# DLRM tower: group products to features by a trip through memory, layer 1 half a step later, layers 2 and 3 a step later

## The chip, the cores and the metric

The kernel runs on one core of one Trainium2 chip. Times are device microseconds (us) of one execution. The kernel before took 403.7 us in the median of three runs (402.6 to 404.81).

## What is computed

For each of 2048 samples, 26 rows of 128 numbers are fetched from 26 tables by index. The features are the products of every pair among those rows, and of every row with the sample's dense vector; the dense vector itself enters twice. Three layers follow.

```
e = stack([tbl_f[ids[:, f]] for f in range(26)], axis=1)      # 2048 x 26 x 128
sd = einsum('bfd,bd->bf', e, dense)
pairs = einsum('bfd,bgd->bfg', e, e)[:, iu, ju]               # iu < ju: 325 pairs
h = concatenate([dense, sd, pairs, dense], axis=1)            # 607 columns
h = maximum(h @ W_top1 + b_top1, 0)                           # 512
h = maximum(h @ W_top2 + b_top2, 0)                           # 256
y = h @ W_top3                                                # 1
```

## The kernel before, in words

Eight steps of 256 samples (HALF; `half(k, first)`), each of two tiles of 128 (t = 0, 1). In a step:

- **Gathers (GpSimd, line 303).** 18 tables are gathered by 18 indirect transfers a tile into `emb[:, t]`, one slot a tile. GpSimd goes through all tiles in order; a tile's gathers wait for `index_ready[t]`, which VectorE gives in `stage_next` once TensorE has turned the slot's earlier tile.
- **Lookups (TensorE, line 333).** The eight tables of 1000 rows lie in SBUF, split in a high and a low part. VectorE compares the indices with row numbers (`one_hot`, line 756, 8 comparisons of 125x256 a table) into one of three buffers (UNITS = 3), and 16 matrix products pick the rows (`hot(k, n)`). Of a step's eight one-hot tables three are made ahead, in the step before (`one_hot_ahead`), the other five during the lookups (`one_hot_again`), each when lookup n - 3 is done. ScalarE copies the result into `embT` (`hot_out`).
- **Turns (line 353).** The gathered rows are transposed in five groups of 4, 4, 4, 4 and 2 tables (`turn`), and copied into `embT` by ScalarE, for t = 1 in turn with VectorE (`turn_copy`). `turn(k, t)` waits for all 18 gathers of the tile.
- **Group products (line 373).** `gram(k, t)` multiplies four samples' rows at a time with themselves (64 products a tile, eight banks, four of them in PSUM at a time). VectorE and ScalarE drain the wanted parts into `dots` (`dots_out`).
- **Products to features.** `dots` holds, on 104 partitions, row against column for 64 groups of four samples. The features must stand on the partitions. Step k does this for step q = k - 1: 13 transposes (`back`, line 401) between the lookups, copied by ScalarE into `pairs` (`back_out`), then 12 more (`pair`, lines 415, 421, 423), from which ScalarE takes `pairs_hi` and VectorE `pairs_lo`.
- **Layers for q = k - 1.** `layer1(q, m)`, four parts of twelve products, between the turns of tile 0; `layer2` between those of tile 1; `layer3` behind `gram(k, 1)`. Each takes high and low parts of data and weights: ScalarE makes `h1` and `h1_hi`, VectorE `h1_lo` (`h1_lo_out`).

The order of each engine's work is written out by hand. All transfers but the gathers come from SP's queue in one order: the casts of the indices (line 216, 640 and 384 KB a step), and the dense rows (line 220). The last step's products go through an end phase of their own, with transposes, on all banks. These lines carry the waits between the steps:

```
def one_hot_again(k, n):
    dve.wait_ge(hot_done, NH * k + n - UNITS + 1)
    one_hot(n)
...
    if first == 0:
        pe.wait_ge(gathered[t], 16 * NG * (k + 1))
```

Of the kernel before, what the change touches and what calls it, by code (L numbers as in the profile page):

```python
# [27 lines left out]
GPH = HALF // SPG  # L28
# [36 lines left out]
BACK, PAIR, LAYER1, LAYER2, LAYER3, USES = 0, 4, 6, 8, 9, 10  # L65
DRAINS = "aaaa" "vv" "aa" "a" "v"
# [21 lines left out]
def build(nc, ids_tiles, ids_hot, dense_t, tables, w1_dense, w1_pairs, b1, w2, b2, w3, y):  # L88
# [4 lines left out]
    with ctx:  # L93
# [20 lines left out]
        pairs = pairs_all[:, 0:SPG * POS].rearrange("p (s f) -> p s f", s=SPG)  # L114
        pairs_hi, pairs_lo = sb("pairs_hi", [128, FCH, HALF], f32r), sb("pairs_lo", [128, FCH, HALF], f32r)
# [35 lines left out]
        gathered = [sem(f"gathered{t}") for t in range(2)]  # L151
# [10 lines left out]
        pairs_hi_ready = sem("pairs_hi_ready")  # L162
# [48 lines left out]
        def _(sp):  # L211
# [56 lines left out]

            def load_next(k):

                sp.wait_ge(onehot_ready, NH * (k + 1))
                load_cast(1, k + 1)
                sp.wait_ge(dense_split, k + 1)
                load_dense(k + 1)
                sp.wait_ge(onehot_ready, NH * (k + 1) + UNITS)
                load_cast(0, k + 2)
# [6 lines left out]
            sp.wait_ge(s_cast[0], 16 * (NHALF + 2))  # L283
# [5 lines left out]
        def _(pool):  # L289
# [6 lines left out]
            def gather(k, t):  # L296
                if k is not None:
                    pool.wait_ge(index_ready[t], k)
                else:
                    pool.wait_ge(s_index, 16)  # L300
                pool.nop(nofuse=True)
                for n, table in enumerate(GATHERED):
                    pool.indirect_dma_start(  # L303
                        emb[:, t, n * D:(n + 1) * D], None, tables[table],
                        bass.IndirectOffsetOnAxis(index[:, t, table:table + 1], 0)).then_inc(gathered[t], 16)
# [9 lines left out]
        def _(pe):  # L315
# [76 lines left out]
            def back(q, i):  # L392

                if i == 0:
                    pe.wait_ge(dots_v, 2 * GB * (q + 1))
                    pe.wait_ge(dots_a, 2 * GB * (q + 1))
                back_into(misc_bank(q, BACK + i), i).then_inc(misc_full, 1)

# [6 lines left out]

            def pair(q, i):

                if i == 0:
                    misc_drained(q, PAIR)
                pair_into(misc_bank(q, PAIR + i), i).then_inc(misc_full, 1)  # L410
# [39 lines left out]
            def layer1(q, m):  # L450

                if m == 0:
                    misc_drained(q, LAYER1)
# [32 lines left out]
            def half(k, first):  # L486
                q = None if first else k - 1
                for n in range(4):
                    hot(k, n, first)
                    if not first:  # L490
                        back(q, n)
                parts = (0, 2), (2, 4), (4, GR)
                if first:
                    for n in range(4, NH):
                        hot(k, n, first)
                        if n - 4 < len(parts):
                            turn(k, 0, *parts[n - 4], opening=True)
                else:
                    hot(k, 4, first)
                    pair(q, 0)  # L500
                    pair(q, 1)
                    for n in range(5, NH):
                        hot(k, n, first)
                    for m in range(M1):
                        if m < len(parts):
                            turn(k, 0, *parts[m])
                        layer1(q, m)
                gram(k, 0)
                turn(k, 1, 0, 2)
                if not first:  # L510
                    layer2(q, 0, 0, M1)
                turn(k, 1, 2, 4)
                if not first:
                    layer2(q, 1, 0, 1)
                turn(k, 1, 4, GR)
                if not first:
                    layer2(q, 1, 1, M1)
                gram(k, 1)
                if not first:
# [3 lines left out]
            half(0, True)  # L523
            pe.wait_ge(s_consts, 48)
            for k in range(1, NHALF):
                half(k, False)
# [46 lines left out]
        def back_out(eng, copy, q, i):  # L573

            misc_wait(eng, q, i)
            pairs_from(copy, misc_ps[i % 2], i).then_inc(misc_v if DRAINS[i] == "v" else misc_a, 1)

# [12 lines left out]
        def pair_bank(i, ps=None):  # L590

            ps = ps or misc_ps[(PAIR + i) % 2]
# [7 lines left out]
        def _(act):  # L600
# [20 lines left out]
            def dots_out(k, t, between={}):  # L621
                for b in range(GB):
# [36 lines left out]
            def half(k, first):  # L659
                q = None if first else k - 1  # L660
                for n in range(4):
                    if first and n == 3:
                        split(4)
                        split(5)
                    if n % 2:
                        hot_out(k, n // 2)
                    if not first:
# [287 lines left out]
```

## Time and profile before

| | |
|---|---|
| median of three runs | 403.7 us (402.6 to 404.81) |
| the profiled execution, its own time | 405.46 us |
| its span, first to last instruction | 403.4 us |
| granted TensorE clock, mean | 0.983 |
| busy: TensorE, VectorE, ScalarE, GpSimd | 92%, 73%, 48%, 69% |

The busy share counts the time in which an engine runs instructions; issuing and waiting are not counted. Matrix products overlap, so the mean of one (some 280 ns) is longer than the distance from one to the next. The chain of waits follows the work back from the last instruction, at each step to what released it.

### The profile page before, as it was taken

What the parts mean: (1) busy time and instruction counts of PE and PEld (TensorE: products, weight loads), DVE (VectorE), ACT (ScalarE), POOL (GpSimd) and SP (SyncE); (2) the same over time, 40 slices, a digit from 0 to 9 for tenths busy, and PEclk for the clock granted to TensorE, in tenths of its full rate; (3) what the DMA queues carried; (4) which work ended last, traced back from release to release, by engine and by line L of the source; (5) the groups of instructions that cost most, each with busy time, mean ns of one, the idle gap of its engine ahead of it and who ended that gap; (6) DMA issues with size and microseconds to landing.
All of it is one profiled execution on the core that took longest, in us unless ns stands there. A gap on an engine that the chain in (4) does not pass through costs nothing.

```text
span 403.4 us, 8587 instructions
## 1 busy us (share of the span) xinstructions
PE 372.8 (92%) x3176; PEld 368.9 (91%) x3176; DVE 294.1 (73%) x934; ACT 194.5 (48%) x613; POOL 277.1 (69%) x295
## 2 busy tenths in 40 slices
PE   0849649999999999999999999999999999999996
PEld 0739639999999999999999999999999999999996
DVE  5997766965779486866789486966789486966753
ACT  2345523347543565347543565347543565347542
POOL 6777777777777777777777777777777777773000
PEclk9998977999999999999999999999999999999999
DMA  7994521331232322241232312331232322331010
GB/s 201 259 253 156 190 62 52 96 120 52 68 93 68 105 54 66 91 119 54 65 94 73 100 52 67 93 121 50 70 92 63 107 54 67 92 121 29 15 40 2
DMA packets 16721, 36.59 MB, mean 91 GB/s; under 512 B 6103, under 2 KB 8023, under 8 KB 16680
## 3 DMA queue, kind: packets, MB, share of 16 engines
q0 software_dynamic: 9216, 18.89, 17.7%
q1 hardware_dynamic: 7464, 17.15, 13.9%
q8 instruction: 26, 0.43, 0.4%
q14 instruction: 15, 0.12, 0.1%
HBM read 36.01 MB, written 0.01 MB: 89 GB/s over the span
## 4 chain that ended last, share of the span: by engine, by line
PE 84%; POOL 9%; issue 3%; DVE 2%; DMA 1%; POOLq 0%
PE hot_ps L333 27%; PE misc_ps L429 15%; PE hot_ps L373 13%; PE dots_ps L373 13%; POOL emb L303 9%; PE turn_ps L353 8%; PE misc_ps L401 3%; PE misc_ps L482 1%; DVE onehot L756 1%; PE misc_ps L415 1%; PE misc_ps L421 1%; PE misc_ps L423 1%; PE hot_ps L429 1%; PE turn_ps L429 1%; PE dots_ps L429 1%
## 5 line engine op out<-in xcount | busy, mean ns | idle before, releaser
L303 POOL DMA_INDIRECT emb<-tbl,index x288 | 276.3, 959 | 89.4 <-issue 85.0
L756 DVE TENSOR_SCALAR onehot<-ids_cast,row_id 125x256 fp32r<-125x256 int32 x536 | 171.6, 384 | 32.5 <-PE hot_ps L333 26.9
L333 PE MATMUL hot_ps<-onehot,hot_hi 125*128 125x256 f32 x512 | 132.0, 296 | 14.5 <-DVE hot_lo L735 14.5
L333 PE MATMUL hot_ps<-onehot,hot_lo 125*128 125x256 f32 x512 | 127.8, 287 | 0.0
L333 PEld LDWEIGHTS hot_ps<-onehot,hot_hi 125*128 125x128 f32 x512 | 100.5, 196 | 15.0 <-issue 13.2
L333 PEld LDWEIGHTS hot_ps<-onehot,hot_lo 125*128 125x128 f32 x512 | 100.8, 197 | 0.0
L373 PE MATMUL hot_ps<-embT 128*122 128x104 f32 x512 | 61.4, 274 | 4.2 <-DVE embT L731 3.1
L373 PEld LDWEIGHTS hot_ps<-embT 128*122 128x122 f32 x512 | 58.9, 191 | 4.6 <-DVE embT L731 3.3
L373 PE MATMUL dots_ps<-embT 128*122 128x104 f32 x512 | 61.1, 273 | 0.0
L373 PEld LDWEIGHTS dots_ps<-embT 128*122 128x122 f32 x512 | 58.6, 191 | 0.0
L602 ACT ACTIVATE embT<-turn_ps 128x512 f32<-128x512 f32 (+1 forms) x64 | 39.8, 659 | 27.6 <-PE turn_ps L353 27.5
L602 ACT ACTIVATE embT<-hot_ps 128x256 f32<-128x256 f32 x64 | 28.1, 521 | 51.1 <-PE hot_ps L333 51.1
L731 DVE COPY dots<-hot_ps 32x104 f32<-32x104 f32 x128 | 32.8, 256 | 24.5 <-PE hot_ps L373 23.2
L353 PE MATMUL turn_ps<-ident,emb 128*128 128x128 f32 x288 | 41.5, 282 | 8.0 <-DMA emb<-tbl,index 7.6
L353 PEld LDWEIGHTS turn_ps<-ident,emb 128*128 128x128 f32 x288 | 33.5, 145 | 10.6 <-DMA emb<-tbl,index 7.9
L602 ACT ACTIVATE dots<-dots_ps 32x104 f32<-32x104 f32 (+1 forms) x128 | 31.8, 248 | 21.1 <-PE dots_ps L373 20.2
L602 ACT ACTIVATE dots<-hot_ps 32x104 f32<-32x104 f32 (+1 forms) x128 | 31.8, 248 | 17.7 <-PE hot_ps L373 16.2
L731 DVE COPY dots<-dots_ps 32x104 f32<-32x104 f32 x128 | 32.8, 256 | 6.5 <-PE dots_ps L373 4.5
L602 ACT ACTIVATE pairs_all<-misc_ps 64x16 f32<-64x16 f32 (+14 forms) x124 | 14.5, 217 | 29.0 <-PE misc_ps L401 29.0
L429 PE MATMUL misc_ps<-pairs_hi,w1p_hi 128*128 128x256 f32 (+1 forms) x84 | 23.7, 283 | 0.0
L429 PE MATMUL misc_ps<-pairs_lo,w1p_hi 128*128 128x256 f32 (+1 forms) x84 | 23.7, 282 | 0.0
L429 PE MATMUL misc_ps<-pairs_hi,w1p_lo 128*128 128x256 f32 (+1 forms) x84 | 23.5, 280 | 0.0
(108 smaller groups left out, 387.9 us busy)
## 6 DMA issues: line engine op xcount, KB each, us to landing
ids_cast<-ids_hot SPq DMA_DIRECT2D x9, 640.0 KB
emb<-tbl,index POOLq DMA_INDIRECT x288
ids_cast<-ids_hot SPq DMA_DIRECT2D x9, 384.0 KB
dots<-tbl SPq DMA_DIRECT2D x3, 448.0 KB
pairs_all<-tbl SPq DMA_DIRECT2D x3, 448.0 KB
dense<-dense_t SPq DMA_DIRECT2D x9, 128.0 KB, 2.1
h<-tbl SPq DMA_DIRECT2D x2, 448.0 KB
h<-w SPq DMA_DIRECT2D x1, 512.0 KB
```

What stands on the lines that cost most here:

```text
L303: pool.indirect_dma_start(emb[:, t, n * D:(n + 1) * D], None, tables[table], bass.IndirectOffsetOnAxis(index[:, t, table:table + 1], 0)).t ...
L333: mm = nc.tensor.matmul(out, part[:, c * D:(c + 1) * D], onehot[0:HOT_K, unit, c, :], start=(c == 0 and part is high), stop=(c == HOT_CH - ...
L353: mm = nc.tensor.transpose(turn_ps[u % 2][:, m * 128:(m + 1) * 128], emb[:, t, n * D:(n + 1) * D], ident[:, :])
L373: mm = nc.tensor.matmul(out[:, :, 0:COLS], group.rearrange("d s r -> d (s r)")[:, 1:PACKED + 1], group[:, :, 0:COLS], start=True, stop=True)
L401: mm = nc.tensor.transpose(ps[:, m * 128:m * 128 + PACKED], dots[0:PACKED, 2 * cp:2 * cp + 2, :].rearrange("p c g -> p (c g)"), ident[0:PA ...
L415: mm = nc.tensor.transpose(ps[:, s * 128:(s + 1) * 128], pairs[:, s, 0:128], ident[:, :])
L421: nc.tensor.transpose(ps[0:FK[2], s * GPH:(s + 2) * GPH], pairs[:, s, 64:MERGED], ident[:, :])
L423: mm = nc.tensor.transpose(ps[0:64, (s + 1) * GPH:(s + 3) * GPH], pairs[:, s, 128:POS], ident[:, :])
L429: mm = nc.tensor.matmul(out, w, x, start=start and n == 0, stop=stop and n == len(terms) - 1)
L602: return nc.scalar.activation(out, in_, ACT.Copy)
L731: return nc.vector.tensor_copy(out, in_)
L756: out = nc.vector.tensor_scalar(onehot[0:HOT_K, n % UNITS, c, :], ids, row_id[0:HOT_K, c:c + 1], None, ALU.is_equal)
```

## The change

`back` and `pair` leave the steps. When `gram(q, 1)` is drained, SP writes `dots` to a buffer in memory by four transfers (`spill_dots`, one for each quarter of the partitions, 26 x 26 pieces of 256 bytes), waits for them, and reads the features back by 25 transfers (`fetch_pairs`; 24 found by `fetches`, and one more) in rows of 1 KB, features on the partitions, into `feats`, which lies in the space of `pairs_all`. ScalarE takes `pairs_hi` from there, VectorE `pairs_lo`, both inside `dots_out(k, 0)`. Layer 1 of q = k - 1 moves between the turns of tile 1, layer 2 of p = k - 2 between the turns of tile 0, layer 3 of p behind `gram(k, 0)`. The last step does layers 2 and 3 for both p and q; step 1 does neither. The first step has a function of its own, with the same layers left out. `turn` waits for the gathers of its own group. Several waits, one-hot pieces and SP's casts move with this. `drained_before` and the end phase stay. Of the functions named `half` in the diff the first is TensorE's, the second ScalarE's, the third VectorE's; `dots_out` is ScalarE's, and VectorE's has the same new wait; `first_half` is VectorE's.

```diff
+def fetches():
+    found = []
+    for cp in range(CPAIRS):
+        at, row, left = first_merged(cp), 2 * cp + 2, width(cp)
+        while left:
+            if at < 128:
+                n = min(left, 128 - at)
+                n = 16 if n in (17, 19, 23) else n
+                found.append((at, 0, 2, 2 * cp, row, n))
+            else:
+                n = left
+                found += [(at - 128 + 64 * side, 2, 1, 2 * cp + side, row, n) for side in range(2)]
+            at, row, left = at + n, row + n, left - n
+    return found
...
+            def spill_dots(q):
+                if q:
+                    sp.wait_ge(s_fetch, 16 * FETCHES * q)
+                sp.wait_ge(dots_v, 2 * GB * (q + 1))
+                sp.wait_ge(dots_a, 2 * GB * (q + 1))
+                for s in range(SPG):
+                    sp.dma_start(bass.AP(spill.tensor, s * GPH, [[ROW, TABLES], [COL, COLS], [1, GPH]]),
+                                 dots[32 * s:32 * s + TABLES, :, :]).then_inc(s_spill, 16)
+
+            def fetch_pairs(q):
+                sp.wait_ge(s_spill, 16 * SPG * (q + 1))
+                if q:
+                    sp.wait_ge(pairs_ready, 2 * q)
+                else:
+                    sp.wait_ge(feats_clear, 1)
+                for part, piece, pieces, column, row, n in fetches():
+                    sp.dma_start(feats[part:part + n, piece:piece + pieces, :],
+                                 bass.AP(spill.tensor, column * COL + (row - 1) * ROW, [[ROW, n], [COL, pieces], [1, HALF]]))\
+                      .then_inc(s_fetch, 16)
+                at = MERGED - 128
+                sp.dma_start(feats[at:at + CPAIRS, 2, :],
+                             bass.AP(spill.tensor, 0, [[2 * COL + 2 * ROW, CPAIRS], [1, HALF]])).then_inc(s_fetch, 16)
+
...
             def load_next(k):
+                if k:
+                    spill_dots(k - 1)
+                    fetch_pairs(k - 1)
                 sp.wait_ge(onehot_ready, NH * (k + 1))
                 load_cast(1, k + 1)
...
             def turn(k, t, first, last, opening=False):
-                if first == 0:
-                    pe.wait_ge(gathered[t], 16 * NG * (k + 1))
                 for g in range(first, last):
                     u = t * GR + g
+                    pe.wait_ge(gathered[t][g], 16 * len(TGROUPS[g]) * (k + 1))
...
+            def turn_and_layer2(k, t, p, before):
+                turn(k, t, 0, 2)
+                layer2(p, 0, 0, M1)
+                turn(k, t, 2, 4)
+                layer2(p, 1, 0, before)
+                turn(k, t, 4, GR)
+                layer2(p, 1, before, M1)
...
+            def half(k):
+                q, p, last = k - 1, k - 2, k == NHALF - 1
+                for n in range(NH):
+                    hot(k, n, False)
+                if p < 0:
+                    turn(k, 0, 0, GR)
                 else:
+                    turn_and_layer2(k, 0, p, 1)
                 gram(k, 0)
+                if p >= 0:
+                    layer3(p)
+                parts = [] if last else [(0, 2), (2, 4), (4, GR)]
+                for m in range(M1):
+                    if m < len(parts):
+                        turn(k, 1, *parts[m])
+                    layer1(q, m)
+                if last:
+                    turn_and_layer2(k, 1, q, M1 - 1)
                 gram(k, 1)
+                if last:
+                    layer3(q)
...
             def dots_out(k, t, between={}):
+                if k and t == 0:
+                    act.wait_ge(s_spill, 16 * SPG * k)
...
             def pair_hi(q, i):
-                misc_wait(act, q, PAIR + i)
-                ps, high, low = pair_bank(i)
-                copy(high, ps).then_inc(pairs_hi_ready, 1)
+                act.wait_ge(s_fetch, 16 * FETCHES * (q + 1))
+                full, high, low = pair_part(i)
+                copy(high, full).then_inc(pairs_hi_ready, 1)
...
+            def half(k):
+                q, p, last = k - 1, k - 2, k == NHALF - 1
+                if p >= 0:
+                    layer1_hi(p, 0)
+                    layer1_hi(p, 1)
+                for b in range(HB):
+                    hot_out(k, b)
+                turn_out(k, 0, 0, GR)
+                dots_out(k, 0, {0: lambda: p < 0 or layer2_out(p), 2: lambda: pair_hi(q, 0), 4: lambda: pair_hi(q, 1)})
...
+            def first_half():
...
+                one_hot_ahead(4, 12)
+                for g in range(GR):
+                    if TURNS[GR + g] == "v":
+                        turn_copy(dve, copy, 0, 1, g)
+                        if g == 1:
+                            dense_lo_out(0)
...
+            def half(k):
+                q, p, last = k - 1, k - 2, k == NHALF - 1
+                if p >= 0:
+                    h1_lo_out(p, 0)
+                    h1_lo_out(p, 1)
+                one_hot_again(k, UNITS)
+                if p >= 0:
+                    h1_lo_out(p, 2)
+                    h1_lo_out(p, 3)
+                for n in range(UNITS + 1, NH):
+                    one_hot_again(k, n)
                 dense_rows(k)
+                if not last:
+                    dve.wait_ge(s_cast[0], 16 * (k + 2))
+                    dve.wait_ge(hot_done, NH * (k + 1))
                     one_hot_ahead(0, 8)
                     stage_next(k, 0)
+                    one_hot_ahead(8, 4)
+                dots_out(k, 0, {3: lambda: pair_lo(q, 0), 5: lambda: pair_lo(q, 1)},
+                         {} if last else {b: (12 + i, 1) for i, b in enumerate((0, 1, 6, 7))})
```

## Rows read from the trace of the kernel before

**Rows 1.** The page, busy us of each engine (share of the span) and instructions.

```profile
PE 372.8 (92%) x3176; PEld 368.9 (91%) x3176; DVE 294.1 (73%) x934; ACT 194.5 (48%) x613; POOL 277.1 (69%) x295
```

**Rows 2.** The page, costliest groups: busy us, mean ns of one | idle before.

```profile
L303 POOL DMA_INDIRECT emb<-tbl,index x288 | 276.3, 959 | 89.4 <-issue 85.0
```

**Rows 3.** Timeline of GpSimd: start us, us, instruction [idle before it, releaser].

```profile
51.13 0.94 POOL L303 DMA_INDIRECT emb<-tbl,index  x1 [0.31 <-issue]
...
95.23 1.00 POOL L303 DMA_INDIRECT emb<-tbl,index  x1 [0.30 <-issue]
...
320.85 1.14 POOL L303 DMA_INDIRECT emb<-tbl,index  x1 [0.30 <-issue]
```

**Rows 4.** Chain of waits, step 5: start us, us, what.

```profile
205.69 2.02 PE hot_ps L333 x16
207.71 0.42 PE misc_ps L401 x4
...
216.75 0.44 PE misc_ps L415 x4
...
223.82 0.88 PE turn_ps L353 x8
...
228.64 2.85 PE misc_ps L429 x24
231.49 1.69 PE hot_ps L373 x16
...
238.31 0.87 PE turn_ps L353 x8
...
243.40 1.69 PE hot_ps L373 x16
...
250.21 0.81 PE misc_ps L482 x8
```

**Rows 5.** Timelines of VectorE and ScalarE, the opening (one row) and step 5.

```profile
54.40 0.71 DVE L731 COPY embT<-turn_ps 128x512 f32<-128x512 f32 x1 [3.18 <-PE turn_ps L353]
...
204.92 0.53 DVE L731 COPY dots<-dots_ps 32x104 f32<-32x104 f32 x2 [0.26 <-PE dots_ps L373]
...
207.75 12.52 DVE L756 TENSOR_SCALAR onehot<-ids_cast,row_id 125x256 fp32r<-125x256 int32 x40 [1.16 <-PE hot_ps L333]
...
228.46 0.84 ACT L638 ACTIVATE h<-misc_ps,b1s 128x256 f32<-128x256 f32 x2 [0.52 <-PE misc_ps L429]
...
229.46 0.64 ACT L602 ACTIVATE h_hi<-h 128x512 fp32r<-128x512 f32 x1
...
230.13 0.77 DVE L735 TENSOR_TENSOR h_lo<-h,h_hi 128x256 fp32r<-128x256 f32 x2 [1.24 <-ACT h_hi L602]
```

**Rows 6.** Chain of waits, end of the first step: start us, us, what.

```profile
49.88 2.47 DMA emb<-tbl,index
...
59.75 3.63 PE hot_ps L373 x16
...
69.78 1.94 PE hot_ps L333 x16
```

**Rows 7.** Busy time by stretch, 60 to 65 us; behind the engines granted clock, DMA share, GB/s.

```profile
60.00:65.00 5.00, 5.00 (x25) 5.00 (x26) 2.19 (x8) 0.99 (x4) 4.01 (x4) 0.50 0.28 79
```

**Rows 8.** Chain of waits, start of step 7 and end of its products.

```profile
341.64 2.02 PE hot_ps L333 x16
...
386.17 0.02 issue
```

**Rows 9.** Timeline of SP's queue: start us, us of an issue.

```profile
26.16 0.43 SPq L263 DMA_DIRECT2D w3s<-w  x1
26.64 0.43 SPq L264 DMA_DIRECT2D b1s<-b  x1
```

**Rows 10.** The page, DMA queues (packets, MB, share) and issues (us to landing).

```profile
q1 hardware_dynamic: 7464, 17.15, 13.9%
...
dense<-dense_t SPq DMA_DIRECT2D x9, 128.0 KB, 2.1
```

More of the change, by code:

```diff
@@ L484, in final @@
                 return mm
[L486 to L491, printed above, removed]
-                parts = (0, 2), (2, 4), (4, GR)
[L493 to L497, printed above, removed]
-                else:
[L499 to L507, printed above, removed]
-                gram(k, 0)
[L509 to L517, printed above, removed]
@@ new lines, in turn_and_layer2 @@
+            def turn_and_layer2(k, t, p, before):
[6 more added lines that the diff above has]
+            def first_half():
+                parts = (0, 2), (2, 4), (4, GR)
+                for n in range(NH):
+                    hot(0, n, True)
+                    if 0 <= n - 4 < len(parts):
+                        turn(0, 0, *parts[n - 4], opening=True)
+                gram(0, 0)
+                turn(0, 1, 0, GR)
+                gram(0, 1)
@@ new lines, in first_half @@
+            def first_half():
+                hot_out(0, 0)
+                split(4)
+                split(5)
+                hot_out(0, 1)
+                for j in range(6, TJ):
+                    split(j)
+                turn_out(0, 0, 0, 2)
+                hot_out(0, 2)
+                turn_out(0, 0, 2, 4)
+                split(TJ)
+                turn_out(0, 0, 4, GR)
+                split(TJ + 1)
+                hot_out(0, 3)
+                act.wait_ge(split_lo, TJ)
+                dots_out(0, 0, {3: lambda: split(TJ + 2), 4: lambda: dense_hi_out(0)})
+                turn_out(0, 1, 0, GR)
+                split(FOLD)
+                dots_out(0, 1)
@@ new lines, in half @@
+            def half(k):
[7 more added lines that the diff above has]
+                dots_out(k, 0, {0: lambda: p < 0 or layer2_out(p), 2: lambda: pair_hi(q, 0), 4: lambda: pair_hi(q, 1)})
+                if last:
+                    for i in range(2):
+                        layer1_out(q, i)
+                        layer1_hi(q, i)
+                    dense_hi_out(k)
+                    turn_out(k, 1, 0, GR)
+                    dots_out(k, 1, {1: lambda: layer2_out(q)})
+                else:
+                    turn_out(k, 1, 0, 4)
+                    layer1_out(q, 0)
+                    turn_out(k, 1, 4, GR)
+                    dots_out(k, 1, {1: lambda: layer1_out(q, 1), 3: lambda: dense_hi_out(k)})
@@ L827, in half @@
                     one_hot_ahead(0, 8)
                     stage_next(k, 0)
-                    for i in range(2):
-                        h1_lo_out(q, i)
-                    one_hot_ahead(8, 4)
-                    dots_out(k, 0, {2: lambda: h1_lo_out(q, 2), 3: lambda: h1_lo_out(q, 3)},
-                             {b: (8 + b, 1) for b in range(4, GB)})
-                if first:
-                    dve.wait_ge(s_raw[jobs[FOLD][0]], landed(jobs[FOLD][0], FOLD))
-                    v = raw[jobs[FOLD][0]]
-                    nc.vector.tensor_tensor(v[:, 0:H1], v[:, 0:H1], v[:, H1:2 * H1], ALU.add).then_inc(s_fold, 1)
+                    one_hot_ahead(8, 4)
@@ L839, in half @@
+                dots_out(k, 0, {3: lambda: pair_lo(q, 0), 5: lambda: pair_lo(q, 1)},
+                         {} if last else {b: (12 + i, 1) for i, b in enumerate((0, 1, 6, 7))})
+                if p >= 0:
+                    result(p)
+                if last:
+                    for i in range(M1):
+                        h1_lo_out(q, i)
+                    dense_lo_out(k)
                 for g in range(GR):
@@ L841, in half @@
                         turn_copy(dve, copy, k, 1, g)
-                        if g == 1:
-                            one_hot_ahead(*((4, 12) if first else (16, 4)))
-                            dense_lo_out(k)
-                stage_next(k, 1)
-                if first:
-                    split(FOLD)
-                    dve.wait_ge(split_lo, NJ)
-                    nc.vector.memset(pairs[:, :, MERGED + CPAIRS:POS], 0.0)
-                dots_out(k, 1, {}, {b: (16 + b, 1) for b in range(GB)} if first else {b: (20 + b // 2, 1) for b in range(1, GB, 2)})
-                if not first:
+                        if not last:
+                            one_hot_ahead(*((16, 4) if g == 1 else (20, 4)))
+                if not last:
+                    stage_next(k, 1)
+                dots_out(k, 1, {} if last else {4: lambda: dense_lo_out(k)})
+                if last:
                     result(q)
```

144 lines of the change are left out of this document (54 added, 90 removed).

## The prediction

> **What bounds the kernel now.** I read the busy shares first. TensorE is busy for 92% of the span, VectorE for 73%, GpSimd for 69% [rows 1]; the reader should see that TensorE is nearly full and distrust the GpSimd share. The grouped lines say why: 288 gathers of 959 ns, and 85.0 us of idle time before them that waits for nothing ("issue"): 0.30 us before each, which no faster neighbour can remove [rows 2]. Its timeline gives the pace: the first gather of tile (1, 0) starts at 51.13 us, the last of tile (6, 1) at 320.85, 215 gathers later [rows 3], so 1.2545 us each and 45.2 us for a step of 36; the few that take over 1 us aside, some 45.0. Then the chain of waits of one step in the middle: the lookups of step 5 (I call their start hot(5), and so on) begin at 205.69, and layer 3 ends at 250.21 + 0.81 = 251.02 with the next lookups behind it: 45.3 us, all of it TensorE [rows 4]. Two engines thus run at almost the same pace, and this is what the reader should carry into the sum: whatever is taken off TensorE in the middle, GpSimd still asks about 45 us for a step.
>
> **What is removed.** 25 transposes a step. The chain shows four back transposes in 0.42 and four pair transposes in 0.44 us; 13 and 12 of them make 1.37 + 1.32 = 2.69 us, seven times, 18.8 us [rows 4]. On ScalarE the copies behind them go; it is 48% busy [rows 1] and on no piece of the chain, so these I cost at nothing.
>
> **What the lookups then wait for.** The eight lookups, 16 products of 0.12 us or 1.92 us each (2.02 for the first [rows 4]), follow each other without transposes between, but there are three one-hot buffers, all filled ahead, so the other five tables of a step are compared after the first lookup has freed a buffer. VectorE needs 12.44 us for those 40 comparisons (207.75 to 220.19), 2.49 a table, more than a lookup. In the kernel before, the comparisons began 2.06 us after the lookups did and ended at 14.50; the transposes gave TensorE something to do meanwhile, and the phase took 18.13 us (205.69 to 223.82) [rows 4, 5]. Now h1_lo_out joins them: two of four subtractions fall into the first 2.06 us (VectorE's last drain, 204.92 to 205.45, ends 0.6 us after the products; ScalarE's h1_hi takes 0.64, two subtractions 0.77 [rows 5]: 2.0), the other two, 0.69, lie between the comparisons. The last lookup starts at 2.06 + 12.44 + 0.69 = 15.2 and ends at 17.2. So of 2.69 us removed only 0.9 is seen here; the rest is a new wait for VectorE.
>
> **The rest of a step** is moved, not changed: turns with layer 2 5.09 (238.31 to 243.40), products 6.81 (to 250.21), layer 3 0.81, turns with layer 1 7.67 (223.82 to 231.49), products 6.81 again [rows 4]. With 17.2 this makes 44.4 us. TensorE's step falls below GpSimd's 45, so in the middle GpSimd sets the time, and the wait goes to the last group of turn(k, 1).
>
> **The opening.** Before, turn(0, 1) waits for all 18 gathers until 52.35; VectorE, idle for 3.18 us until its first copy at 54.40, then puts twelve comparisons and dense_lo between its two copies, so products start at 59.75 [rows 5, 6]. After, four groups can turn as they land, and the comparisons stand ahead of the copies, in that idle time; 0.4 of it is lost again to the round from one copy to the next turn. I count 2.8 us: products from about 56.95. TensorE still has some 5 us almost without work ahead of them, as before, when its granted clock was 0.50 from 60 to 65 us, the lower of the two levels [rows 7]; I leave that loss in, so hot(1) begins at 69.78 [rows 6] - 2.8 = 67.0. Step 1 has no layer 2 or 3: lookups 16.5, five turns behind their copies 4.1, then 6.8 + 7.7 + 6.8: 41.9, ending at 108.9. The last gather of tile (1, 1) starts at 95.23 [rows 3] and lands 2.47 us later, as the one at 49.88 did [rows 6]: 97.7, TensorE asks at 99: no wait.
>
> **Steps 2 to 6.** At 44.4 a step TensorE would begin hot(7) at 108.9 + 222.0 = 330.9. GpSimd allows: last gather of tile (6, 1) at 320.85, 0.2 longer than most, landed at 323.5 [rows 3, 6]; then one turn 0.22, two parts of layer 1 2.85, products 6.81 [rows 4]: 333.4. The later counts: 333.4 against 341.64 before [rows 8], 8.2 us gained.
>
> **Step 7** pays for the delay. It holds layers 2 and 3 twice: 17.2 + 5.1 + 6.8 + 0.8, layer 1 without turns 5.7, and then layer2(6) follows its own layer 1: relu 0.84, h1_hi 0.64, two subtractions 0.77 [rows 5] and the steps between, of which 0.9 us of turns cover part (1.6 us of wait). With turns and layer 2 5.1, a copy 0.4 and products 6.8 it is 49.3, against 44.5 before (341.64 to 386.17) [rows 8]. Products end at 382.7, 3.5 us earlier. One comparison ahead of the last result copy (2.49 / 8, some 0.3 to 0.4 [rows 5]) is gone: 3.9 us in all. The end phase is otherwise kept; the moved memset (0.1) runs beside it.
>
> **The trip through memory** I cost at nothing, covered by the lookups. From the end of products: drain 0.6; four spills on SP's queue at 0.48 an issue (26.16 to 26.64) [rows 9] 1.9; landing 2.1, as dense [rows 10]; 2704 pieces of 256 bytes; 25 fetches at 0.48, 12.0; landing 2.1. No row shows such pieces. Lower bound by bytes: 0.69 of 17.15 MB at 13.9% of 403.4 us, 2.3 us. Upper bound by packets: 2704 / 7464 of the same 56 us, 20.3 us [rows 10]. I take 2.3, since the packets of that row average nine times the bytes. Sum 21.0 us. The features are wanted by pair_hi inside dots_out(k, 0); with four product banks TensorE stands still only if they aren't there by about 22.3 + 6 x 0.85 - 1.1 = 26.3 (24.6 in step 1): the phase and turns, six banks, and the copies still between. So 3.6 to 5.3 us are spare. SP's queue holds the casts behind this; the next cast lands some 3 us later than before, and its reader is 25 us off.
>
> The rows show no store of small pieces, so the landing above is a load's. The Trainium skill ("DMA: Bandwidth & Descriptors", Specifications) speaks against the change here: under 512 bytes a transfer loses line rate, as the engine reads, modifies and writes. By an estimate from that rule, a read and a write instead of a write, the spill would take 4.6 instead of 2.3 us and the trip 23.3; the sum would be the same, with 1.3 us spare in step 1. No row here shows it.
>
> **Sum.** On the profiled execution 403.4 - 3.9 = 399.5 of span; its own time was 405.46, about 2 us more than the span and 1.8 above the 403.7 median, so the difference goes to the median: 399.8. I add 0.4 for gathers slowed a little by the new traffic: 400.2 us.
>
> **Rivals.** (1) *The step is not shorter than GpSimd's.* If drains, subtractions or the moved layers cost TensorE 0.9 us more in each step than worked out, it again paces itself: at 45.3 the gain is 2 us, at 45.8 about nothing. For it: ScalarE and VectorE take more into dots_out(k, 0), 0.84 us of relu, some 0.64 and 0.4 of feature copies on ScalarE, while VectorE waited only 0.26 us for a bank [rows 5]; against: eight banks make 2.1 us of that. 401.7 to 404.5. (2) *GpSimd slows.* Some gathers take 1.00 or 1.14 instead of 0.94 us [rows 3]; some 16 fall into a trip of 21 us, and if a third of them take 0.2 longer it is 1 us a step: six steps make 406. Against: SP's casts already share the DMA engines with them in each step. (3) *The features come late*, on the other side: the point is a spill that takes more than about 5.9 us in all in step 1 (7.6 later); at 10 us step 1 loses 4.1 us and each later one 2.4, of which the wait for GpSimd takes back some 0.6 in the middle: about 415. For it: packets, not bytes, may set the price (20.3); against: 0.12 us is what 2.3 KB takes. (4) *More comes back*: lookups not held by VectorE in step 7 (2.0) and the full clock in the opening (no use, GpSimd comes later), h1 without a wait (1.6): 396.5. (5) *The change does nothing on the path*, the 18.8 us being only cover: 403.7; it lies in (1).
>
> **How the numbers follow.** Forecast 0.50, own range 398.5 to 401.7; (1) with (5) 0.20; (2) 0.10; (3) 0.12; (4) 0.08. About 0.5%, 2 us, is what a measurement tells from no change: faster is below 401.7, the forecast and (4), less 0.03 for the edge of its range: 0.55. Same up to 405.7: (1), half of (2) and a little of the forecast less what of (1) is slower: 0.25. Slower: (3), half of (2), the tail of (1): 0.20. The range leaves out the lower half of (4) and nearly all of (3): 396.5 to 407.
>
> **What would show it.** Right: no rows of lines 401, 415 to 423 in the middle; lookups 4 to 7 of a step waiting for onehot, 0.5 us each; the phase 17.2; TensorE waiting for emb at the last group of turn(k, 1) in steps 3 to 6; hot(7) near 333.4; step 7 near 49 us. Wrong: pair_hi on ScalarE waiting for feats with TensorE idle in the products (rival 3); gathers above 1.0 us in a row (2); no wait for emb and a step above 45.2 (1).

## The result, and the profile after

The changed kernel takes 402.48 us in the median of 17 runs (401.27 to 406.36); the kernel before, in 17 runs beside it, 404.07 (402.15 to 405.54). The ratio is 0.9962 [0.9944, 0.998]: 0.4% faster, less than the 0.5% set as the bound for "faster", and 2.3 us above the forecast of 400.2, though inside its range. The profiled execution took 402.44 us, its span is 400.5, its granted clock 0.981.

The page of the changed kernel: busy time by engine, the queue of SP's transfers (packets, MB, share), the gathers (busy, mean ns | idle before).

```profile
PE 360.1 (90%) x3001; PEld 350.2 (87%) x3001; DVE 283.0 (71%) x909; ACT 183.0 (46%) x494; POOL 278.1 (69%) x295
...
q1 hardware_dynamic: 30399, 24.12, 21.0%
...
L359 POOL DMA_INDIRECT emb<-tbl,index x288 | 277.3, 963 | 89.3 <-issue 86.6
```

TensorE has lost 12.7 us of busy time and 175 products against [rows 1], which is seven times 25 transposes; the span fell by 2.9. The gathers take nearly what they took [rows 2].

The chain of waits of the changed kernel: the opening, one step in the middle, the start of step 7 and the end of its products.

```profile
41.78 3.60 PE hot_ps L428 x16
...
60.64 3.60 PE hot_ps L428 x16
...
69.60 1.94 PE hot_ps L389 x16
...
199.01 1.72 PE dots_ps L428 x16
...
202.03 0.76 DVE h_lo L783 x2
202.79 2.45 DVE onehot L804 x8
205.23 0.66 DVE h_lo L783 x2
205.89 9.87 DVE onehot L804 x32
215.76 0.04 issue
215.81 2.18 PE hot_ps L389 x16
217.99 0.88 PE turn_ps L408 x8
...
243.59 1.72 PE dots_ps L428 x16
...
332.86 1.72 PE dots_ps L428 x16
...
384.12 0.82 PE misc_ps L524 x8
```

The step in the middle is the same one as in [rows 4] and [rows 5]. Those rows and the prediction call it step 5; counted from hot(1) at 69.60 us it is step 4, and so it is called here. No sum hangs on the name. Its chain is no longer TensorE from end to end. The products of the step before end at 199.01 + 1.72 = 200.73, and until 215.81 the chain runs over drains and VectorE: two subtractions of h1_lo, a table's comparisons, the other two subtractions, four tables. The lookups phase ends at 217.99 and takes 17.1 us from its start behind those products; step 4 ends at 243.59 + 1.72 = 245.31. hot(7) is at 332.86 + 1.72 = 334.58 (before 341.64 [rows 8]), 7.1 us earlier, and the products of step 7 end at 384.12 (before 386.17), 2.05 us earlier. Step 7 took 49.5 us in place of 44.5.

The waits of the changed kernel (us in total, times, longest) on TensorE and on SP's queue.

```profile
PE hot_ps L389 <- DVE onehot L804: 6.3, 20, 0.4
PE turn_ps L408 <- DVE embT L779: 4.9, 1, 4.9
...
SPq L314 <- DMA spill<-dots: 25.3, 7, 4.6
```

The second of them lies in the opening, where a turn of tile (0, 1) waits for VectorE's first copy. The timeline of the changed kernel, by engine: GpSimd's first gather of tile (1, 0) and last of (6, 1); SP's stores and loads in step 4; ScalarE's first copy of the features there.

```profile
51.40 0.94 POOL L359 DMA_INDIRECT emb<-tbl,index  x1 [0.31 <-issue]
...
322.04 0.94 POOL L359 DMA_INDIRECT emb<-tbl,index  x1 [0.30 <-issue]
...
201.35 2.49 SPq L304 DMA_DIRECT2D spill<-dots  x4
207.05 8.47 SPq L314 DMA_DIRECT2D pairs_all<-spill  x24
215.56 0.30 SPq L318 DMA_DIRECT2D pairs_all<-spill  x1
...
225.39 0.63 ACT L646 ACTIVATE pairs_hi<-pairs_all 128x512 fp32r<-128x512 f32 x1
```

The stores are issued within 2.5 us, landed when the loads begin 3.2 us later, and the last load is issued at 215.9, 15.1 us after the products. With a landing of 2.1 [rows 10] the features are there at some 218; ScalarE takes them at 225.39 and waits for nothing (the row has no idle time before it). The trip is covered with 7 us to spare in this step; in steps 5 and 6, where the stores land later, it is about 6, and in step 1 about 3.

The windows of the changed kernel in the opening (PE, PEld, DVE, ACT, POOL busy, granted clock, DMA share, GB/s):

```profile
39.00:42.00 3.00, 0.22 (x1) 0.26 (x2) 0.79 (x1) 1.61 (x3) 2.39 (x3) 0.78 0.58 187
42.00:45.00 3.00, 3.00 (x16) 3.00 (x16) 0.99 (x3) 0.50 (x2) 2.08 (x4) 0.50 0.54 129
```

and one of them for the kernel before:

```profile
42.00:45.00 3.00, 3.00 (x31) 3.00 (x30) 1.69 (x7) 1.65 (x7) 2.39 (x3) 1.00 0.63 178
```

In the changed kernel the first tile's turns go earlier, group by group, and TensorE then has 0.22 us of work in three; the products that follow run at 0.50 of full speed, the lower of the two levels, 1.2 GHz: 16 of them where the kernel before did 31. The second tile's products start at 60.64, not earlier than the 59.75 of [rows 6], and hot(1) is at 69.60, where 69.78 was and 67.0 was forecast.

### The profile page after: what moved, and what is told of

It is laid out like the page before. It is cut to its first block, busy times and chain, and to the rows that moved or that the text cites. A ratio compares the mean times of both kernels' runs of the same rounds, so it can differ in the third digit from the quotient of the medians.

```text
span 400.5 us, 8371 instructions
## 1 busy us (share of the span) xinstructions
PE 360.1 (90%) x3001; PEld 350.2 (87%) x3001; DVE 283.0 (71%) x909; ACT 183.0 (46%) x494; POOL 278.1 (69%) x295
## 3 DMA queue, kind: packets, MB, share of 16 engines
q1 hardware_dynamic: 30399, 24.12, 21.0%
## 4 chain that ended last, share of the span: by engine, by line
PE 59%; DVE 31%; ACT 4%; DMA 3%; issue 2%; SPq 1%; DVEq 0%
DVE onehot L804 26%; PE misc_ps L471 15%; PE hot_ps L428 14%; PE dots_ps L428 14%; PE turn_ps L408 7%; PE hot_ps L389 4%; DMA h<-tbl 3%; DVE h_lo L783 2%; PE misc_ps L524 2%; ACT h_hi L646 1%; DVE hot_lo L783 1%; ACT embT L646 1%; DMA pairs_all<-w_pairs 1%; ACT dots L646 1%; PE hot_ps L471 1%
## 5 line engine op out<-in xcount | busy, mean ns | idle before, releaser
L804 DVE TENSOR_SCALAR onehot<-ids_cast,row_id 125x256 fp32r<-125x256 int32 x512 | 161.7, 383 | 16.9 <-PE hot_ps L389 12.5
L389 PE MATMUL hot_ps<-onehot,hot_hi 125*128 125x256 f32 x512 | 129.2, 292 | 23.3 <-DVE hot_lo L783 16.9
L389 PE MATMUL hot_ps<-onehot,hot_lo 125*128 125x256 f32 x512 | 125.4, 284 | 0.0
L389 PEld LDWEIGHTS hot_ps<-onehot,hot_hi 125*128 125x128 f32 x512 | 98.7, 193 | 29.1 <-issue 18.8
L389 PEld LDWEIGHTS hot_ps<-onehot,hot_lo 125*128 125x128 f32 x512 | 98.9, 193 | 0.0
L428 PE MATMUL hot_ps<-embT 128*122 128x104 f32 x512 | 63.2, 278 | 4.3 <-ACT embT L646 3.6
L428 PEld LDWEIGHTS hot_ps<-embT 128*122 128x122 f32 x512 | 60.5, 196 | 5.2 <-issue 3.6
L783 DVE TENSOR_TENSOR h_lo<-h,h_hi 128x256 fp32r<-128x256 f32 x32 | 12.3, 420 | 11.1 <-ACT h_hi L646 11.0
```

The source lines that it names most:

```text
L389: mm = nc.tensor.matmul(out, part[:, c * D:(c + 1) * D], onehot[0:HOT_K, unit, c, :], start=(c == 0 and part is high), stop=(c == HOT_CH - ...
L428: mm = nc.tensor.matmul(out[:, :, 0:COLS], group.rearrange("d s r -> d (s r)")[:, 1:PACKED + 1], group[:, :, 0:COLS], start=True, stop=True)
L783: return nc.vector.tensor_tensor(out, full, high, ALU.subtract)
L804: out = nc.vector.tensor_scalar(onehot[0:HOT_K, n % UNITS, c, :], ids, row_id[0:HOT_K, c:c + 1], None, ALU.is_equal)
```

## The experiments

Three questions: why does the forecast's opening gain not show in the time; who sets the pace of a step; and what does the trip cost. In what follows hot(k) is read from the chain, medians are of the runs of one call, ratios are to the kernel before.

**The opening undone in part, and the opening filled.** The first kernel lets the first tile's turns wait for the whole tile again, as before the change; the second tile's turns and the order of VectorE's work stay changed. The second gives TensorE 26 transposes of the identity ahead of the first tile's products and 40 ahead of the last two groups of the second tile's turns, so that the full clock is kept; nothing reads them.

```diff
+                if opening and first == 0:
+                    for g in range(GR):
+                        pe.wait_ge(gathered[t][g], 16 * len(TGROUPS[g]))
```

```diff
...
+                fill(26)
                 gram(0, 0)
-                turn(0, 1, 0, GR)
+                turn(0, 1, 0, 3)
+                fill(40)
+                turn(0, 1, 3, GR)
                 gram(0, 1)
```

> The changed kernel, but the turns of the very first tile wait for all its 18 gathers, as before; TensorE then has work close ahead of gram(0, 0), which ran at a granted clock of 0.50 in the changed kernel. Theory (GpSimd is the floor: the last gather of tile (6, 1) starts at 322.04 us in the changed kernel and hot(7) follows 12.5 us later whatever the opening does): gram(0, 0) at full clock, hot(1) about 3 us sooner (66.6), but TensorE then waits for emb in step 6 and the time stays within 0.5 us of the changed kernel, 402.5, ratio to before about 0.996. Rival (what the opening loses is lost to the end): 399.5, ratio 0.989.

> The changed kernel with 26 transposes of the identity ahead of gram(0, 0) and 40 ahead of the fourth group of turn(0, 1), into a bank that the first step does not use; they only keep TensorE busy. Theory (GpSimd is the floor): the clock stays at full speed through the opening, hot(1) begins some 5 us sooner (64.5), TensorE waits for the gathers of turn(k, 1) from step 1 on, hot(7) stays at 334.5, time 402.5. Rival (the opening counts): 397.2, ratio 0.983.

Measured: 403.15 us, ratio 0.9984 [0.9963, 1.0004], and 402.72 us, 0.9971 [0.9951, 0.9992]. Neither is faster than the changed kernel. In the first the first tile's products did run at full clock (16 in 1.92 us, from 42.85), but hot(1) came at 68.65 and not at the 66.6 that was expected: a turn of tile (0, 1) still waited 5.2 us for VectorE's first copy, which stands behind twelve comparisons. The chain of the filled one: hot(1), the last gather of tile (6, 1) with its landing, the products ahead of hot(7).

```profile
65.73 1.94 PE hot_ps L389 x16
...
320.48 2.49 DMA emb<-tbl,index
...
331.40 1.72 PE dots_ps L428 x16
```

Its opening gained 3.9 us against the changed kernel's 69.60, and at hot(7), 333.12, only 1.5 are left of it: a gather stands on the chain now, and TensorE waits for emb 1.2 us in all. In the medians not even that much shows. In the first kernel the chain ahead of hot(7) (335.08) comes from a gather too. What the opening wins is eaten by the wait for GpSimd, as the forecast's own sum says it would be (333.4 counts, not 330.9).

One more execution bears on the opening. The late kernel below has the changed kernel's opening without an edit, and there the first tile's products, which start at 41.58, ran at 1.00:

```profile
42.00:45.00 3.00, 3.00 (x31) 3.00 (x30) 1.77 (x7) 1.57 (x7) 2.39 (x3) 1.00 0.49 156
```

VectorE's drains of them ended at 50.6, the second tile's products started at 57.98 and hot(1) came at 66.8, close to the forecast's 67.0. So the opening's gain is there when TensorE keeps its clock, and differs from one execution to the next.

**Half of the comparisons taken away.** In steps 1 to 7 only four of eight comparisons are made for the tables compared during the lookups. The second kernel also gathers only 16 of the 18 tables from step 1 on, and its turns wait no more for the last two.

```diff
...
-                    one_hot_again(k, n)
+                    dve.wait_ge(hot_done, NH * k + n - UNITS + 1)
+                    one_hot(n, range(1, HOT_CH, 2))
```

```diff
-                for n, table in enumerate(GATHERED):
+                for n, table in enumerate(GATHERED if k is None else GATHERED[:16]):
...
```

> The changed kernel, but of the eight comparisons of a table that are made during the lookups of steps 1 to 7 only four are made (the others' one-hot rows stay those of an earlier table), so that VectorE no longer paces the lookups. Theory (two bounds, VectorE in the lookups and GpSimd behind it): the phase falls from 17.06 to about 15.6 us, TensorE's own step to 43, but it then waits for emb; hot(7) stays near 334.5 and only step 7 is 1.5 us shorter: 401.0. Rival (VectorE is the only thing in the way): seven times 1.5 us, 392.0.

> As half_compare, and from step 1 on only 16 of the 18 tables are gathered (the last two keep the rows of step 0), so that GpSimd's step is 32 x 1.25 = 40 us. Theory (GpSimd was the floor behind VectorE): TensorE sets the pace again at about 43 us a step, hot(7) at about 326, time 392. Rival (something else holds the steps, or they aren't held): the same time as half_compare.

Measured: 403.4 us, ratio 0.9973 [0.9954, 0.9991], and 389.71 us, 0.9645 [0.9608, 0.9682]. In the first the wait for onehot is gone and nothing is gained; the chain at the end of step 6 says why:

```profile
322.00 0.30 issue
322.31 3.69 DMA emb<-tbl,index
325.99 0.04 issue
326.04 0.44 PE turn_ps L408 x2
```

It comes to TensorE from GpSimd. TensorE waits 9.5 us for emb in all, seven times. Its hot(7) came at 336.13, 1.5 us later than the changed kernel's, and that took back the 1.8 us by which its step 7 is shorter, so that the expected 401.0 was missed. With two gathers a tile fewer that wait is gone, TensorE's steps are 42.7 us, hot(7) is at 323.68, and the time falls by 13.7 us. So VectorE paces a step of 44.5 us, and GpSimd, with 45.3 in the changed kernel and 45.6 in the first of these two, is a little slower still: its lead is used up by step 6, or sooner if TensorE's step is shorter. Taking VectorE's part alone away gains nothing.

**The kernel before, looked at once more.** Nothing is edited; only whether its first profiled execution was a typical one is asked.

> The kernel before once more, for a second profiled execution. Theory (the profiled execution that the prediction was made against was some 1.4 us slower than the middle of the runs, and the excess lies in the opening, of which TensorE's later work makes up nothing): hot(1) before 69.78 us, the steps again 45.3 us, and the time lower by what hot(1) is earlier. Rival (the excess lies in the steps): hot(1) at 69.8 and shorter steps.

Its time was 404.43, its span 402.4. The chain again: hot(7) and the last products of step 7.

```profile
340.79 2.02 PE hot_ps L333 x16
...
383.60 1.72 PE dots_ps L373 x16
```

hot(7) is 0.85 us earlier than in [rows 8]; the steps are the same 45.33 us, and hot(1), at 68.91, is 0.87 us earlier. Of that, 0.35 us is the last gather of tile (0, 1), which landed sooner (52.00); behind 60 us the lower clock ended sooner too. The last gather of tile (6, 1) starts at 320.87, as in [rows 3]. So of the 1.03 us between these two executions 0.87 lie in the opening, and the gathers of the later steps took no part in it. That is one further execution; how the openings of the other runs lay is not known.

**The last two subtractions behind the comparisons.**

```diff
-                one_hot_again(k, UNITS)
+                for n in range(UNITS, NH):
+                    one_hot_again(k, n)
                 if p >= 0:
                     h1_lo_out(p, 2)
                     h1_lo_out(p, 3)
-                for n in range(UNITS + 1, NH):
-                    one_hot_again(k, n)
```

> The changed kernel with the last two h1_lo_out of a step moved behind its comparisons; layer 2 wants them only after the lookups. Theory (GpSimd is the floor of the steps, VectorE paces the lookups): the phase falls from 17.06 to 16.4 us; in steps 2 to 6 this is given back in waits for emb, step 7 keeps it: 401.8. Rival (no floor): 6 x 0.67 = 4 us, 398.5.

Measured: 402.93 us, ratio 0.9961 [0.9937, 0.9985], no different from the changed kernel (401.8 was expected). Two of the steps fell to 44.0 as they should, another took 47.15: TensorE waited 3.6 us for emb, and this execution's last gather of tile (6, 1) started only at 323.39. The same bound again.

**25 transposes put back.** Transposes of the identity between the lookups, 4, 4, 4, 1 and 12, where the removed ones stood; nothing reads them.

```diff
                     hot(k, n, False)
+                    fill({0: 4, 1: 4, 2: 4, 3: 1, 4: 12}.get(n, 0))
```

> The changed kernel with 25 transposes of the identity a step (4, 4, 4, 1 behind the first four lookups and 12 behind the fifth, as the removed ones stood), without copies; the memory trip stays. Theory (the removed transposes were half cover for VectorE's comparisons): the phase grows from 17.06 to about 18.3 us, a step from 44.5 to 45.7; less 0.5 a step of room to GpSimd, in all about 6 us: 408. Rival (they were cover altogether): 402.5. Rival (all of their 2.69 us counted): 7 x 2.69 less the room, 418.

Measured: 409.21 us, ratio 1.0133 [1.0093, 1.0173], 6.7 us above the changed kernel, on average 0.96 in each of seven steps. The profile shows 0.7 to 1.0 in steps 2 to 6 (steps of 45.40), 0.9 in step 7 and 3.0 in step 1, where this execution's products behind a wait for copies began at the lower clock (16 in 3.43 us in place of 1.95). The chain of a step:

```profile
204.97 1.92 PE hot_ps L389 x16
206.89 0.44 PE misc_ps L538 x4
...
215.98 1.31 PE misc_ps L538 x12
217.29 5.76 PE hot_ps L389 x48
...
250.37 1.92 PE hot_ps L389 x16
```

It is TensorE alone again, like [rows 4], without a wait for onehot. The 25 transposes are worth 0.9 us of the 2.69 that they take; the rest only filled time in which TensorE now waits for VectorE. This kernel also splits the change in two: with the transposes in it, the delayed layers and the trip alone make the kernel 4.9 us slower than the kernel before (404.3 here), which is what step 7 pays (5.0); taking the transposes out gives 6.7 back.

**The features made late.** 32 small loads on SP's queue between the stores and the fetch, into a buffer that nothing reads.

```diff
+                for i in range(32):
+                    sp.dma_start(extra[:, i * M2:(i + 1) * M2], w3).then_inc(s_extra, 16)
                 sp.wait_ge(s_spill, 16 * SPG * (q + 1))
```

> The changed kernel with 32 more small loads on SP's queue in each step, between the spill and the fetch (into a scratch tile), some 12.5 us of issues. The features were fetched 7 to 8 us before pair_hi took them. Theory (the trip is covered until it ends about 10 us later than now): it comes some 3 us too late for the fourth bank behind it; each step is some 2 to 3 us longer, about 417. Rival (the trip has much more room, or less): 402.5, or over 430.

Measured: 463.23 us, ratio 1.1517 [1.144, 1.1594], far more than the 417 that was expected. The timeline of one step, SP and ScalarE:

```profile
228.27 2.44 SPq L305 DMA_DIRECT2D spill<-dots  x4
230.75 16.81 SPq L312 DMA_DIRECT2D extra<-w  x32
247.66 9.03 SPq L319 DMA_DIRECT2D pairs_all<-spill  x24
...
258.26 0.63 ACT L652 ACTIVATE pairs_hi<-pairs_all 128x512 fp32r<-128x512 f32 x1 [6.19 <-DMA pairs_all<-spill]
```

and its windows behind the stall:

```profile
255.00:258.00 3.00, 0.00 (x0) 0.00 (x0) 0.00 (x0) 0.00 (x0) 2.39 (x3) 1.00 0.30 67
...
260.00:263.00 3.00, 3.00 (x17) 3.00 (x16) 2.49 (x9) 1.89 (x7) 2.39 (x3) 0.50 0.32 102
```

This is how late features look: ScalarE 6.19 us behind, TensorE still for want of a product bank, and then the lower clock level (0.50) behind the stall. The indices for the gathers come late too: GpSimd waits 32.1 us for VectorE in all, 0.9 in the changed kernel. In the changed kernel's profile ScalarE doesn't wait for the features at all, so rival 3 is out. That a step grew by 6 to 11 us where the features came 6 to 10 us too late was not expected; in most steps it is more than the stall, and I haven't divided the rest among these causes.

**The stores without small pieces.** Each partition's 26 pieces of 256 bytes go out as one run of 6656 bytes, to other places.

```diff
-COL, ROW = 32 * SPG * GPH, SPG * GPH
+COL, ROW = TABLES * SPG * GPH, SPG * GPH
...
-                    sp.dma_start(bass.AP(spill.tensor, s * GPH, [[ROW, TABLES], [COL, COLS], [1, GPH]]),
+                    sp.dma_start(bass.AP(spill.tensor, s * TABLES * COLS * GPH, [[COLS * GPH, TABLES], [GPH, COLS], [1, GPH]]),
```

> The same four stores and 25 loads a step, but the stores write each partition's 6656 bytes in one run and no longer in 26 pieces of 256 bytes; it leaves the order of the features wrong. Theory A (the small pieces slow the gathers): GpSimd's step goes back from 45.32 to 45.16 us, the last gather of tile (6, 1) starts near 321 and no more at 322.0, hot(7) is 1 us sooner, ratio 0.993 to 0.995. Theory B (the small pieces cost only time that is covered): the stores land some 2 us after the last issue in place of 3.2, the features come 1 us or more sooner, the gathers keep 45.3 us a step, and the ratio stays at 0.996 to 0.997.

Measured: 403.1 us, ratio 0.9954 [0.9935, 0.9972], the same as the changed kernel. SP's timeline in step 4, and its queue on the page:

```profile
202.81 2.27 SPq L304 DMA_DIRECT2D spill<-dots  x4
208.01 8.49 SPq L314 DMA_DIRECT2D pairs_all<-spill  x24
...
q1 hardware_dynamic: 12199, 24.12, 21.1%
```

From the first store's issue to the first load's it is 5.2 us, 5.7 with the small pieces; over steps 1 to 6 it is 5.2 to 6.8 (mean 5.9) and 5.4 to 7.2 (mean 6.3). SP's queue moved 12199 packets and not 30399, yet the DMA engines were busy with them for the same share of the span, 21.1% and 21.0%. The gathers ran at 45.21 us a step and not 45.32, the last of tile (6, 1) started at 321.00; that is what theory A asked for, but hot(7) came at 335.90, as TensorE's own opening was later here (hot(1) at 70.73). Theory B holds for the time. On the gathers, one execution of each decides nothing, but the other profiles lean to theory A: 45.16 and 45.22 us a step in the two of the kernel before, and 45.28 to 45.57 in the seven with small pieces and all gathers (the late kernel left out).

**Step 7 shortened.** In the last step only, the late subtractions, and the first three groups of turns between lookups 4 to 7; ScalarE's copies and layer 2 follow that order.

```diff
                     hot(k, n, False)
+                    if last and 4 <= n < 7:
+                        turn(k, 0, n - 4, n - 3)
...
-                if p >= 0:
+                if p >= 0 and not last:
                     h1_lo_out(p, 2)
                     h1_lo_out(p, 3)
...
```

> Step 7 alone is changed: the last two subtractions of h1_lo go behind the comparisons, and the first three groups of turn(7, 0) go between lookups 4 to 7, where TensorE now waits 0.26 to 0.42 us four times for a one-hot table. Theory (GpSimd sets hot(7), TensorE alone what follows): hot(7) stays at 334 to 335 us, step 7 falls from 49.5 by 0.5 to 0.7 (subtractions) and by up to 1.3 (three groups of 0.44), so to 47.5 to 48.3, and the whole gain arrives: 400.6 us, ratio to the kernel before 0.991 to 0.993. Rival (VectorE's comparisons or the later h1_lo take it back in step 7): layer 2 of the step two earlier waits for h_lo, step 7 above 49, ratio 0.995 to 0.997.

Measured: 401.64 us (400.94 to 402.23), ratio 0.9926 [0.99, 0.9952], the lowest median of the kernels that do the whole work. The chain: start of step 7, its lookups, end of its products.

```profile
335.25 9.61 PE hot_ps L389 x80
344.86 0.44 PE turn_ps L408 x4
345.29 1.91 PE hot_ps L389 x16
...
351.98 0.44 PE turn_ps L408 x4
...
382.71 0.82 PE misc_ps L524 x8
```

Step 7 fell from 49.5 to 47.5 us, with nothing of VectorE on the chain, and no gather waits behind it to take that back. The interval is below 1 by itself, but it overlaps the changed kernel's, so that the gain over that one rests on the profile: 2.1 us in step 7, of which this execution's later hot(7) took 0.7. Between the medians it is 0.8 us.

## Why the prediction was wrong

By its steps:

- **Transposes, lookups, the new wait: right.** 2.69 us removed, 0.9 seen, forecast and measured (the kernel with 25 put back). Phase 17.2 forecast, 17.1 measured; step 44.4 and 44.4 to 44.7. The wait for onehot was forecast at 0.5 us for lookups 4 to 7 and is at most 0.4, 20 times in place of 28.
- **The trip: right in its answer, too long in its working.** 25 loads were counted at 0.48 us an issue and take 0.35; from the products to the features' landing it is some 17 us in step 4 and 20 in step 1 in place of 21.0, which is 7 and 3 us before ScalarE takes them. (The forecast's 3.6 to 5.3 us were counted to a later point, where TensorE would stand still.) The Trainium skill's rule on transfers under 512 bytes ("DMA: Bandwidth & Descriptors", Specifications), by which the prediction gave an estimate of twice the bytes' time for the stores, isn't borne out in that size: with pieces 26 times as long the stores and their landing took 0.4 us less of 6.3 in the mean, the DMA engines' share was the same, and the rule's 2.3 more would have been covered too.
- **Step 7: right** (49.3 forecast, 49.5 measured; the terms as printed add up to 49.5, not 49.3).
- **The opening: wrong.** "I count 2.8 us: products from about 56.95" and hot(1) at 67.0; they start at 60.64, and hot(1) is at 69.60. The step kept the clock loss from 60 to 65 us and saw no other: turns that go earlier leave TensorE idle ahead of the first tile's products, which then run at 0.50. VectorE is done with their drains 2.8 us later than in the kernel before (53.3 against 50.5), so the twelve comparisons fill no idle time but hold the copies up: they begin at 53.9, the first copy at 57.7, and a turn waits 4.9 us for it. Where the same opening kept its clock and started as early (the late kernel), hot(1) was at 66.8; in the first kernel with half the comparisons it kept its clock but started at 43.08, and hot(1) was at 69.39. The price in the time is small, since GpSimd's bound lies near: the filled opening shows it, where 3.9 us became 1.5 at hot(7) and none in the median.
- **GpSimd's bound: right in kind, a little low.** By the last gather of (6, 1) hot(7) could be at 333.4; that gather started at 322.04 and not 320.85, which gives 322.04 + 2.5 + 0.22 + 2.85 + 6.81 = 334.4. Measured 334.58, but without the wait for emb that the forecast named as its sign: in this execution hot(7) is where TensorE's own steps put it, the forecast's 330.9 plus 2.6 from the opening, 0.4 from step 1 and 0.7 from the five steps behind it. That this falls together with the gathers is luck. The bound itself shows in four other profiles, where a gather stands on the chain ahead of hot(7) (333.1 to 336.1): both openings, the first kernel with half the comparisons, and the late subtractions. The gathers took 45.32 us a step and not 45.16; in other executions of these kernels it is 45.2 to 45.6.
- **The sum: here the forecast fell.** "Its own time was 405.46, about 2 us more than the span and 1.8 above the 403.7 median, so the difference goes to the median: 399.8." The difference had been worked out against an execution whose opening was slower than usual. The forecast's hot(7), 333.4, is an absolute time set by the gathers, and the end behind it was worked out as a time too; taking 1.8 us off that sum because the execution had been slow has no ground in it, as an excess in the opening, which TensorE carries through every step of the kernel before, doesn't move the gathers. Set against its own execution the same sum gives 405.46 - 3.9 + 0.4 = 402.0, and the changed kernel's profiled execution took 402.44. The second look at the kernel before fits: 404.43 against 402.44 is 2.0 us, made of 6.2 at hot(7), less 5.0 in step 7, and 0.7 at the end; against the first execution the same pieces are 7.1, 5.0 and 0.85, and the difference 3.0. A part of the 1.8 was the median itself: 403.7 came from three runs, and 17 gave 404.07. That an excess is lost this way is worked out from these profiles; no run tests it by itself. Where the changed kernel's own opening is as late as 69.6 us or later, TensorE carries that lateness to hot(7) there as well (265.0 to 265.2 us from hot(1) in three profiles: its own, the one with straight stores and the one with step 7 shortened). So of the 2.3 us by which the forecast missed, 1.8 are this step; the rest is hot(7), 1.2 us late, and step 7, 0.2 longer, less the 0.4 set aside for the gathers and an end phase 0.5 better than worked out.

Of the rivals, the features late (3) and no effect on the path (5) are out by the late kernel and by the 25 put back; GpSimd's last gather came later (2), but by 1.2 us over six steps and not by 6; more did not come back (4), since the opening's part was lost and VectorE held the lookups of step 7. So the time fell where rival 1 had put its own, but not by its mechanism: TensorE's step is shorter than 45.3, and the gain of the middle is there, 7.1 us. It is given back in step 7, as forecast, and the forecast subtracted it from a time that lacked the excess it held.

## What to carry to other kernels

When a change makes another engine the bound, work out the new time as an absolute one, from that engine's timeline, and don't subtract a difference from the median: the execution profiled has an excess of its own, and it need not be one of the engine that sets the pace next. Work taken off the busiest engine is worth what its neighbours don't need at that place; here 0.9 us of 2.69. And the step that pays for a pipeline's delay at its end is the place to shorten: no gather is waited for behind it, and in the profile of the shortened step the 2.1 us that it lost stayed lost, while some 1.7 us a step taken from the lookups of steps 1 to 6 brought nothing.

## What the runs showed of the hardware

- Stores in 256-byte pieces cost hardly more than in runs of 6656 bytes: 6.3 and 5.9 us in the mean of six steps from the first issue to the first load behind the landing, for the same 0.69 MB a step, and 21.0% and 21.1% of the span in DMA time on SP's queue; in step 4 SP took 0.62 and 0.57 us to issue one.
- An issue on SP's queue took 0.35 us for a fetch of the features and 0.53 for the small loads of the late kernel (16.81 for 32).
- TensorE's granted clock was 0.50 (1.2 GHz) in two of the stretches shown, where TensorE had stood nearly idle just before: 0.22 us of work in 39 to 42 us of the changed kernel, none in 255 to 258 of the late one. In 42 to 45 us it was 1.00 in the kernel before and in the late one, which had 1.85 and 1.25 us of work in 39 to 42.
